# Token routing split in two sorting passes: quads 0 to 5 apart from quads 6 and 7, with eight halves of the shared expert inside the item loop

## The chip, the cores and the metric

The kernel runs on one core of a Trainium2 chip, in one launch. The metric is the device time of one execution in microseconds (us), the median over several runs. The trace is that of one profiled execution.

## The reference

The input has 16 x 256 = 4096 tokens of width 128, in float32. Two blocks follow one another, each with a layer norm ahead and a residual around it.

The first block is linear attention with 16 heads of width 8: `q` and `k` go through `elu + 1`, `kv` and the sum of `k` are formed over the 256 tokens of a sequence, `out = (q kv) / (q ksum + eps)`, then an output matrix and a bias.

The second block is a mixture of experts:

```
logits = x @ router.T;  top 2 of 16 experts;  gates = sigmoid(top values)
moe    = sum over the 2 chosen experts e: gate * (silu(x @ G_e) * (x @ U_e)) @ D_e     (inner width 128)
shared = (silu(x @ SG.T) * (x @ SU.T)) @ SD.T                                          (inner width 256)
out    = x + moe + shared
```

Each token is so computed by two experts (8192 token-expert pairs), and every token by the shared expert.

## The kernel before

**Attention, in quads.** The tokens are worked in 8 quads of 512 (`NQ`, `QTOK`). A pipeline of steps (`step` in each engine's block) runs the first norm, the attention, the second norm, the router and the ranking of several quads side by side. For each quad and chosen expert VectorE computes the row of a DRAM tensor `routed` to which the token's row is to go (`rows1` to `rows3`, L692 to L711). `routed` has a region of 4224 rows of 520 bytes for each expert; the rows of an expert stand one behind another in it, from row 128 of the region on.

**Scatter.** GpSimd writes the normed token rows into `routed` with indirect DMAs of 128 rows each (L383), 8 for each quad, 64 in all, in the order of the quads. It is the engine's only work up to the loop. Ahead of each region SyncE writes 128 zero rows (`t_still`, L320) at the start of the kernel, then fills the accumulator `Y` with zeros (L324, L327). Behind the last real row of each region 128 zero rows, the pads, are written once the counts of all quads are known: 8 regions by SyncE (L333) and 8 by ScalarE (L517), each as 128 packets of 520 bytes, at addresses read from `pad_at` (L858).

**Items.** The 8192 pairs sorted by expert make 64 blocks of 128 rows. A block that crosses from one expert to the next is worked once for each, so that there can be up to 64 + 15 = 79 items of one block and one expert (`MAX_ITEMS`). A table made on TensorE and VectorE after the last quad (L858 to L907, `t_table`) holds for each item its row in `routed`, its expert's weights and its place in `Y`. The loop runs `ITEMS` = 80 items always, in `TURNS` = 5 turns of `BODY` = 16: the first turn is written out (`body(0, True)`), the others are a hardware loop whose start reads the next 16 to 20 table entries into registers (the helper `values`, L302). A table entry behind the last real item gives zeros.

For an item SyncE loads 128 rows into `XS` (L354, L359, L343); TensorE transposes them (L1180) and the hidden rows of the item three before (L1183), multiplies by gate and up weights (L1189) and, for the item four before, by the down weights (L1197); ScalarE copies the transposes (L498) and computes silu (L502); VectorE multiplies (L830), adds the gated result to `Y` (L838) and adds the row number (L843). A completed block of `Y` is written by GpSimd to its tokens' places in the DRAM tensor `results` (L400), 64 indirect DMAs; each waits until the item that ends its block (or the block after it) has been added, by entries of `done`.

**Shared expert.** It is worked in 16 halves of 256 tokens (`HALVES`). On TensorE a half is `shared_gu` (gate and up, L1005) and `shared_d` (down, L1015), on ScalarE a silu of 512 columns (L508), on VectorE a product (`shared_h`, L849) and an addition to the residual (`shared_add`, L854). `AHEAD` = 7 halves stand ahead of the loop, 4 stand in the loop, one in each turn but the first, as matmuls put between those of the items (`piece_gu` L1204, `piece_d` L1209), and 5 stand behind it.

**End.** When all of `results` has been written, SyncE reads it back: six quads whole (L368) and the last two in four halves (L370). VectorE adds the two rows of each token to the residual (`total`, L958 and L960; `total_half`, L967 and L969), and ScalarE's queue stores each quad (L546, L549).

**Order ahead of the loop.** SyncE runs its instructions in program order: the pads, then waits for the scatters of all quads (the first 2 loads may go before the last quad's scatter, by `first_need`), for the table and for the pads, and then issues the 16 loads of the first turn.

## Time and profile before

| | |
|---|---|
| median of 3 runs | 241.89 us (240.18 to 243.39) |
| the profiled execution's own time | 242.57 us |
| its span from first to last instruction | 240.7 us |
| TensorE matmul busy | 212.1 us (88%) |
| TensorE weight load busy | 172.5 us (72%) |
| VectorE busy | 162.1 us (67%) |
| ScalarE busy | 128.2 us (53%) |
| GpSimd busy | 123.4 us (51%) |
| granted TensorE clock, mean | 0.98 of full |

The profile gives busy time of each engine, a chain of what released what, and a timeline. A share is a mean over stages that differ: attention up to about 103 us, then the end of the scatter and the table with shared halves, the item loop from about 124 to 212 us, and the end. TensorE is PE, its weight load PEld, VectorE DVE, ScalarE ACT, GpSimd POOL and SyncE SP; a trailing q is the queue of instructions that an engine's sequencer runs (register loads, DMA issues). Matmuls are pipelined, so the start of the next instruction tells more than the duration of one.

### The profile page before, as it was taken

What the parts mean: (1) busy time and instruction counts of PE and PEld (TensorE: products, weight loads), DVE (VectorE), ACT (ScalarE), POOL (GpSimd) and SP (SyncE); (2) the same over time, 40 slices, a digit from 0 to 9 for tenths busy, and PEclk for the clock granted to TensorE, in tenths of its full rate; (3) what the DMA queues carried; (4) which work ended last, traced back from release to release, by engine and by line L of the source; (5) the groups of instructions that cost most, each with busy time, mean ns of one, the idle gap of its engine ahead of it and who ended that gap; (6) DMA issues with size and microseconds to landing.
All of it is one profiled execution on the core that took longest, in us unless ns stands there. A gap on an engine that the chain in (4) does not pass through costs nothing.

```text
span 240.7 us, 5386 instructions
## 1 busy us (share of the span) xinstructions
PE 212.1 (88%) x1334; PEld 172.5 (72%) x1335; DVE 162.1 (67%) x759; ACT 128.2 (53%) x341; POOL 123.4 (51%) x132
## 2 busy tenths in 40 slices
PE   5989999999999889899959899989979979989920
PEld 2556777777777776468839888878968978968810
DVE  4786899989889858376415656546545645662796
ACT  2768897798695442611136655546546646542200
POOL 0000005777777777777603766757657657774000
PEclk9999999999999999999988999999999999999995
DMA  7999997211111111159324533433434433112998
GB/s 224 415 402 142 207 341 233 64 55 44 59 55 55 49 58 55 57 131 144 80 68 115 143 100 105 114 95 100 110 84 114 109 89 88 55 50 47 363 391 285
DMA packets 26842, 33.06 MB, mean 137 GB/s; under 512 B 4531, under 2 KB 21046, under 8 KB 26694
## 3 DMA queue, kind: packets, MB, share of 16 engines
q1 hardware_dynamic: 18934, 21.16, 31.3%
q0 software_dynamic: 4096, 8.46, 11.1%
q10 hardware_dynamic: 3792, 3.21, 4.8%
q8 instruction: 8, 0.13, 0.3%
q14 instruction: 12, 0.10, 0.1%
HBM read 15.74 MB, written 12.75 MB: 118 GB/s over the span
## 4 chain that ended last, share of the span: by engine, by line
PE 45%; issue 13%; DVE 12%; POOL 10%; DMA 9%; ACT 8%; SPq 2%; POOLq 1%; DVEq 0%; ACTq 0%
POOL routed L383 9%; PE pZ L1189 8%; PE pQ L1189 8%; PE pKVN L1045 4%; PE pKVN L1197 4%; DMA routed<-ZB,ROWS 4%; PE pN L1197 4%; PE pKVN L1204 3%; PE pT L1180 2%; PE pT L1183 2%; PE pN L1096 2%; PE pN L1183 2%; PE pN L1180 2%; PE pKV L1035 2%; DMA X<-x 2%
## 5 line engine op out<-in xcount | busy, mean ns | idle before, releaser
L383 POOL DMA_INDIRECT routed<-ZB,ROWS x64 | 61.7, 964 | 57.1 <-DVE ROWS L711 38.2
L400 POOL DMA_INDIRECT results<-Y x64 | 61.5, 960 | 39.1 <-DVE Y L843 23.9
L838 DVE SCALAR_TENSOR_TENSOR Y<-pN,XS,Y 128x128 f32 x40 | 14.0, 351 | 20.4 <-PE pN L1197 13.9
L498 ACT COPY attT<-pT 128x256 f32<-128x256 f32 (+1 forms) x42 | 15.2, 363 | 22.5 <-PE pT L1183 16.8
L1189 PE MATMUL pQ<-WF,attT 128*128 x80 | 25.5, 401 | 0.3 <-ACT attT L498 0.3
L838 DVE SCALAR_TENSOR_TENSOR Y<-pKVN,XS,Y 128x128 f32 x40 | 14.0, 350 | 17.3 <-PE pKVN L1197 17.1
L1189 PE MATMUL pZ<-WF,attT 128*128 x80 | 25.5, 401 | 0.0
L498 ACT COPY attT<-pN 128x256 f32<-128x256 f32 (+1 forms) x41 | 15.1, 368 | 12.1 <-PE pN L1183 11.7
L1180 PE MATMUL pT<-CN,XS 128*128 128x128 f32 x40 | 11.3, 284 | 7.2 <-issue 5.2
L1197 PEld LDWEIGHTS pKVN<-WF,attT 128*128 128x128 f32 x80 | 15.4, 194 | 2.2
L1197 PEld LDWEIGHTS pN<-WF,attT 128*128 128x128 f32 x80 | 15.2, 192 | 2.5 <-issue 0.4
L1197 PE MATMUL pKVN<-WF,attT 128*128 x80 | 15.7, 279 | 0.0
L1197 PE MATMUL pN<-WF,attT 128*128 x80 | 15.6, 276 | 0.2 <-ACT attT L498 0.2
L1045 PE MATMUL pKVN<-WA,XNT 128*128 128x256 f32 x64 | 15.6, 387 | 0.0
L426 ACT ACTIVATE XN<-X,a_rs 128x128 f32<-128x128 f32 x32 | 13.2, 486 | 3.1 <-DVE a_rs L594 3.1
L502 ACT ACTIVATE att<-pQ 128x128 f32<-128x128 f32 x40 | 11.1, 278 | 4.7 <-PE pQ L1189 2.8
L502 ACT ACTIVATE att<-pZ 128x128 f32<-128x128 f32 x40 | 11.2, 280 | 4.2 <-PE pZ L1189 2.3
L989 PE MATMUL pZ<-ones 128*128 128x512 bf16 x39 | 10.8, 422 | 2.8 <-DVE V L560 2.8
L1189 PEld LDWEIGHTS pQ<-WF,attT 128*128 128x128 f32 x80 | 12.3, 193 | 1.1 <-issue 0.6
L1045 PEld LDWEIGHTS pKVN<-WA,XNT 128*128 128x128 f32 x64 | 11.6, 190 | 1.9 <-ACT XNT L441 0.5
L830 DVE TENSOR_TENSOR att<-pZ,att 128x128 f32<-128x128 f32 x40 | 11.3, 281 | 2.5 <-ACT att L502 2.5
L830 DVE TENSOR_TENSOR att<-pQ,att 128x128 f32<-128x128 f32 x40 | 11.3, 282 | 2.5 <-ACT att L502 2.5
(192 smaller groups left out, 515.2 us busy)
## 6 DMA issues: line engine op xcount, KB each, us to landing
XS<-routed SPq DMA_DIRECT2D x80, 65.0 KB, 1.9
Y<-pad SPq DMA_DIRECT2D x1, 4160.0 KB, 27.4
WF<-w_ffn SPq DMA_DIRECT2D x1, 3456.0 KB, 14.4
ZB<-results SPq DMA_DIRECT2D x6, 512.0 KB, 6.1
X<-x SPq DMA_DIRECT2D x8, 256.0 KB, 5.4
routed<-pad SPq DMA_DIRECT2D x25, 65.0 KB, 13.0
out<-X ACTq DMA_DIRECT2D x6, 256.0 KB, 5.0
routed<-ZB,ROWS POOLq DMA_INDIRECT x64, 2.3
```

Source lines behind the costliest of these rows:

```text
L383: nc.gpsimd.indirect_dma_start(routed, bass.IndirectOffsetOnAxis(ap=ROWS[:, q, t, k:k + 1], axis=0), Z[:, q, t, k, :], None).then_inc(scat ...
L400: nc.gpsimd.indirect_dma_start(results, bass.IndirectOffsetOnAxis(ap=Y[:, b * YROW + D:b * YROW + D + 1].bitcast(U32), axis=0), Y[:, b * Y ...
L426: i = nc.scalar.activation(XN[:, q % 2, t, :], X[:, bass.ds(q * QTOK + t * D, D)], ACT.Identity, bias=a_rs[:, 5, bass.ds(q * QUAD + t, 1)] ...
L498: nc.scalar.copy(xhT[:, j % 2, a:b, :], pXH[j % 2][:, a:b, :]).then_inc(s_xhT, 1)
L502: nc.scalar.activation(sg[:, j % 2, :], pGU[j % 2][:, 0:EXP_DIM], ACT.Silu).then_inc(s_silu, 1)
L830: nc.vector.tensor_tensor(h[:, j % 2, :], pGU[j % 2][:, EXP_DIM:2 * EXP_DIM], sg[:, j % 2, :], ALU.mult).then_inc(s_h, 1)
L838: nc.vector.scalar_tensor_tensor(part, pY[j % 2], XS[:, j, D + 1:D + 2], part, ALU.mult, ALU.add).then_inc(s_y, 1)
L989: nc.tensor.matmul(bank[:, :], ones[:, :], ones[:, :].unsqueeze(1).to_broadcast([P, QUAD, P]), start=True, stop=True)
L1045: i = nc.tensor.matmul(pKVN[:, t, :], XNT[:, q % 2, t * P:(t + 1) * P], WA[:, W_KV:W_KV + 2 * D], start=True, stop=True)
L1180: i = nc.tensor.transpose(pXH[j % 2][:, 0, :], XS[:, j, 0:D], ident)
L1189: nc.tensor.matmul(pGU[j % 2][:, 0:2 * EXP_DIM], xhT[:, j % 2, 0, :], WF[:, bass.ds(w, 2 * EXP_DIM)], start=True, stop=True).then_inc(s_gu, 1)
L1197: nc.tensor.matmul(pY[j % 2], xhT[:, (j + 3) % 2, 1, :], WF[:, 2 * EXP_DIM:][:, bass.ds(w, D)], start=True, stop=True).then_inc(s_D, 1)
```

## The change

The quads are sorted in two passes, quads 0 to 5 and quads 6 and 7. `routed` has 32 regions and one more for zeros (each of 3200 rows), one for each pass and expert; pass 0 has 48 blocks, pass 1 has 16. There can be 64 + 31 = 95 items, so that `ITEMS` is 96 in 6 turns. `chosen_all` counts each pass by itself.

The pads of pass 0 take their addresses from a sum of one row, four small matmuls and one VectorE instruction in the step of quad 6; those of pass 1 follow after the last quad. All 32 are issued by SyncE, pass 0 first, each as 16 packets of 4160 bytes instead of 128 of 520; ScalarE issues none. The zeros ahead of the regions are 33 DMAs instead of 17. The first turn's loads wait for the scatters and pads of pass 0 and the table, not for those of pass 1, which the loads from the second turn on wait for. The chain `first_count`, `first_late`, `first_need` goes away. The table's column of weights is made by a product and a sum over 32 groups. GpSimd reads its `done` entries four at a time.

Of the shared halves 5 stand ahead of the loop, 8 in it (two in each of turns 1 to 3, one in turns 4 and 5, none in turn 0) and 3 behind it. The six quads of pass 0 are read back from `results` once their 48 blocks are written and the last load has been issued; the halves of quads 6 and 7 when the 16 blocks of pass 1 are written. VectorE's totals of quads 0 to 2 come first behind the loop, and ScalarE's queue stores quads between its silus.

The diff, cut, with its indentation reduced inside functions:

```
-REGION = TOKENS + P
+PASSES = 2
+GROUPS = PASSES * EXPERTS
+QPASS = 6
+REGION = QPASS * QTOK + P
...
 BLOCKS = PAIRS // P
-MAX_ITEMS = BLOCKS + EXPERTS - 1
+BPASS = QPASS * QUAD * TOP_K
+MAX_ITEMS = BLOCKS + GROUPS - 1
...
-AHEAD = 7
-PIECES = TURNS - 1
+AHEAD = 5
+PAIRED = 3
+PIECES = PAIRED + TURNS - 1
...
-FIRST = 2
-DONE_FIRST = 16
-DUE = {3: (0,), 2: (1,), 1: (2, 3)}
+FIRST = 4
+DONE_AT_ONCE = 4
+DUE = {4: (0, 1, 2), 3: (3,), 2: (4,), 1: (5,)}
...
+slots_of = {2: [{"gate": 0, "silu": 2, "up": 4, "product": 6, "down": 8, "add": 10},
+                {"gate": 9, "silu": 11, "up": 12, "product": 14, "down": 15, "add": 15}],
+            1: [{"gate": 1, "silu": 3, "up": 5, "product": 8, "down": 10, "add": 13}], 0: []}
+def pieces_of(it, count):
+    k = it * 2 - 2 if count == 2 else it + (PAIRED - 1)
+    return [(k + p, at) for p, at in enumerate(slots_of[count])]
 def banks_of(i):
...
-    for g in range(EXPERTS + 1):
+    for g in range(GROUPS + 1):
         sp.dma_start(routed[g * REGION:g * REGION + P, :].rearrange("(p r) c -> p r c", r=PAD_ROWS),
                      pad[0:P // PAD_ROWS, :, :]).then_inc(t_still, 16)
...
     sp.dma_start(Y[:, BLOCKS * YROW:], pad[:, 0, :]).then_inc(t_zero, 16)
-    sp.wait_ge(t_still, 16 * (EXPERTS + 1))
-    sp.wait_ge(t_pad, 2)
-    for at in values(sp, pad_at[0:1, 0:EXPERTS // 2], EXPERTS * REGION):
-        sp.dma_start(routed[bass.ds(at, P), :], pad[:, 0, :]).then_inc(t_pads, 16)
+    sp.wait_ge(t_still, 16 * (GROUPS + 1))
+    for p in range(PASSES):
+        sp.wait_ge(t_pad, 2 + p)
+        for at in values(sp, pad_at[0:1, p * EXPERTS:(p + 1) * EXPERTS], GROUPS * REGION):
...
-    sp.wait_ge(t_first, 4)
-    need = nc.values_load_multi_w_load_instructions(first_need[0:1, :], engines=(sp.engine,), min_val=1,
-                                                    max_val=2)[1]
-    sp.wait_ge(scat[0], 16 * QUAD * TOP_K * NQ // 2)
-    sp.wait_ge(scat[1], 16 * QUAD * TOP_K * (NQ // 2 - 1))
+    sp.wait_ge(scat[0], 16 * QUAD * TOP_K * QPASS)
+    sp.wait_ge(t_pads[0], 16 * EXPERTS)
     sp.wait_ge(t_table, 2)
-    at = values(sp, table[0:1, T_ROW, 0:FIRST], EXPERTS * REGION)
-    for j in range(FIRST):
-        sp.wait_ge(rows_in, need[j])
-        sp.dma_start(XS[:, j, :], routed[bass.ds(at[j], P), :]).then_inc(xs[j], 16)
-    at += values(sp, table[0:1, T_ROW, FIRST:BODY], EXPERTS * REGION)
-    sp.wait_ge(t_pads, 16 * EXPERTS)
-    sp.wait_ge(scat_last, 16 * QUAD * TOP_K)
-    for j in range(FIRST, BODY):
-        sp.dma_start(XS[:, j, :], routed[bass.ds(at[j], P), :]).then_inc(xs[j], 16)
+    for a, b in ((0, FIRST), (FIRST, BODY)):
+        at = values(sp, table[0:1, T_ROW, a:b], GROUPS * REGION)
+        for j in range(a, b):
+            sp.dma_start(XS[:, j, :], routed[bass.ds(at[j - a], P), :]).then_inc(xs[j], 16)
+    sp.wait_ge(scat[1], 16 * QUAD * TOP_K * (NQ - QPASS))
+    sp.wait_ge(t_pads[1], 16 * EXPERTS)
     with sp.Fori(1, TURNS) as it:
         load(it, rows(it))
-    for s_ in ysc:
-        sp.wait_ge(s_, 16 * BLOCKS // 4)
-    for q in range(WHOLE):
+    def results_of(q):
         sp.dma_start(YL[:, q, :].rearrange("p (b f) -> p b f", b=SPQ), res_v[q]).then_inc(yl[q], 16)
+    for s_ in ysc[0]:
+        sp.wait_ge(s_, 16 * BPASS // 4)
+    for q in range(QPASS):
+        results_of(q)
+    for s_ in ysc[1]:
+        sp.wait_ge(s_, 16 * (BLOCKS - BPASS) // 4)
     for i in range(2 * WHOLE, HALVES):
         sp.dma_start(YL[:, i // 2, (i % 2) * TOP_K * HALF:(i % 2 + 1) * TOP_K * HALF],
                      res_v[i // 2, :, i % 2, :]).then_inc(yh[i], 16)
...
                     routed, bass.IndirectOffsetOnAxis(ap=ROWS[:, q, t, k:k + 1], axis=0),
-                    Z[:, q, t, k, :], None).then_inc(scat[q % 2] if q < NQ - 1 else scat_last, 16)
+                    Z[:, q, t, k, :], None).then_inc(scat[q // QPASS], 16)
...
-    for part in (done[0:1, 0:DONE_FIRST], done[0:1, DONE_FIRST:]):
-        if need:
-            pool.wait_ge(t_pads, 16 * EXPERTS)
-            pool.wait_ge(scat_last, 16 * QUAD * TOP_K)
-            pool.sem_inc(rows_in, 1)
-        need += nc.values_load_multi_w_load_instructions(part, engines=(pool.engine,), min_val=1, max_val=ITEMS)[1]
...
         if b == 0 or b - 1 in LAST:
-            wait_apart(pool, s_acc, need[sum(a < b for a in LAST)])
+            k = sum(a < b for a in LAST)
+            if k == len(need):
+                need += nc.values_load_multi_w_load_instructions(
+                    done[0:1, k:k + DONE_AT_ONCE], engines=(pool.engine,), min_val=1, max_val=ITEMS)[1]
+            wait_apart(pool, s_acc, need[k])
...
     for i in range(AHEAD):
         shared(i)
-        if i == 2:
-            act.wait_ge(t_still, 16 * (EXPERTS + 1))
-            act.wait_ge(t_pad, 2)
-            for at in values(act, pad_at[0:1, EXPERTS // 2:], EXPERTS * REGION):
-                act.dma_start(routed[bass.ds(at, P), :], pad[:, 0, :]).then_inc(t_pads, 16)
...
+            for k, at in pieces_of(it, pieces):
+                if j == at["silu"]:
+                    act.wait_ge(h_gu, k + (AHEAD + 1))
+                    act.wait_ge(h_h, k + AHEAD)
+                    nc.scalar.activation(sh_s[0][:, 0:2 * WIDE], piece[:, 0:2 * WIDE], ACT.Silu).then_inc(h_silu, 1)
...
+    def store(q):
+        act.wait_ge(c_out, q + 1)
+        act.dma_start(out_v[q], quad(X1, q).rearrange("p (b f) -> p b f", b=SPQ)).then_inc(s_out, 16)
     for i in range(AFTER, HALVES):
         shared(i)
-    for q in range(WHOLE):
-        act.wait_ge(c_out, q + 1)
-        act.dma_start(out_v[q], quad(X1, q).rearrange("p (b f) -> p b f", b=SPQ)).then_inc(s_out, 16)
+        for q in DUE.get(HALVES - i + 1, ()):
+            store(q)
+    store(QPASS - 1)
     for i in range(2 * WHOLE, HALVES):
         act.wait_ge(c_out, i - WHOLE + 1)
         act.dma_start(out_v[i // 2, :, i % 2, :], X1[:, i * HALF:(i + 1) * HALF]).then_inc(s_out, 16)
...
+        if q == QPASS:
+            nc.vector.tensor_tensor(pad_at[0:1, 0:EXPERTS], pZ[0:1, 256:256 + EXPERTS],
+                                    CN[0:1, C_BASE:C_BASE + EXPERTS], ALU.add).then_inc(t_pad, 1)
...
     dve.wait_ge(t_cnt, 1)
-    nc.vector.tensor_tensor(pad_at[0:1, :], pZ[0:1, 256:256 + EXPERTS], CN[0:1, C_BASE:C_BASE + EXPERTS],
-                            ALU.add).then_inc(t_pad, 1)
-    nc.vector.tensor_copy(first_all[:, :], pZ[0:1, 256:273]).then_inc(t_first, 1)
-    nc.vector.tensor_copy(cnt_e[:, :], pZ[0:EXPERTS, 0:P]).then_inc(t_cnts, 1)
+    nc.vector.tensor_tensor(pad_at[0:1, EXPERTS:], pZ[0:1, 256 + EXPERTS:256 + GROUPS],
+                            CN[0:1, C_BASE + EXPERTS:C_BASE + GROUPS], ALU.add).then_inc(t_pad, 1)
+    nc.vector.tensor_copy(cnt_e[:, :], pZ[0:GROUPS, 0:P]).then_inc(t_cnts, 1)
...
+    nc.vector.tensor_tensor(before_w[:, :], before[:, :], CN[:, C_NEXT:C_NEXT + GROUPS], ALU.mult).then_inc(t_v, 1)
+    dve.wait_ge(t_v, 8)
+    nc.vector.tensor_reduce(table_f[:, T_EXP:T_EXP + 1], before_w[:, :], AX.X, ALU.add)
+    nc.vector.tensor_scalar(table_f[:, T_ROW:T_ROW + 1], item_r[:, 1:2], float(P), float(GROUPS * REGION),
...
+            for k, at in pieces_of(it, pieces):
+                if j == at["product"]:
+                    dve.wait_ge(h_up, k + 1)
+                    dve.wait_ge(h_silu, k + (AHEAD + 1))
+                    dve.wait_ge(h_d, k + AHEAD)
+                    nc.vector.tensor_tensor(sh_h[0][:, 0:2 * WIDE], piece[:, 0:2 * WIDE], sh_s[0][:, 0:2 * WIDE],
+                                            ALU.mult).then_inc(h_h, 1)
+                if j == at["add"]:
+                    dve.wait_ge(h_d, k + (AHEAD + 1))
+                    x1 = X1[:, bass.ds(k * WIDE + AHEAD * HALF, WIDE)]
+                    nc.vector.tensor_tensor(x1, pSD[:, 0:WIDE], x1, ALU.add).then_inc(h_add, 1)
+    body(0, True, 0)
+    with dve.Fori(1, PAIRED + 1) as it:
+        body(it, False, 2)
+    with dve.Fori(PAIRED + 1, TURNS) as it:
+        body(it, False, 1)
...
+    for q in DUE[HALVES - AFTER + 1]:
+        total(q)
     for i in range(AFTER, HALVES):
         shared_h(i)
         if i > AFTER:
             shared_add(i - 1)
         for q in DUE.get(HALVES - i, ()):
             total(q)
-    total(4)
-    total(5)
     shared_add(HALVES - 1)
...
+        if q == QPASS:
+            for t in range(QUAD):
+                i = nc.tensor.matmul(pZ[0:1, 256:256 + EXPERTS], ones[:, 0:1], chosen_all[:, t, 0, :],
+                                     start=(t == 0), stop=(t == QUAD - 1))
...
+                if j == at["gate"]:
+                    pe.wait_ge(h_h, k + AHEAD)
+                    piece_gu(k, 0, F_SG)
+                if j == at["gate"] + 1:
+                    piece_gu(k, 1, F_SG).then_inc(h_gu, 1)
+                if j == at["up"]:
+                    pe.wait_ge(h_silu, k + (AHEAD + 1))
+                    piece_gu(k, 0, F_SU)
+                if j == at["up"] + 1:
+                    piece_gu(k, 1, F_SU).then_inc(h_up, 1)
+                if j == at["down"]:
+                    pe.wait_ge(h_h, k + (AHEAD + 1))
+                    pe.wait_ge(h_add, k + AHEAD)
+                    for t in range(WIDE // P):
+                        i = piece_d(t)
+                    i.then_inc(h_d, 1)
...
     for t in range(QUAD):
-        nc.tensor.matmul(pZ[0:EXPERTS, 0:P], chosen_all[:, t, :], ones[:, :], start=(t == 0), stop=(t == QUAD - 1))
+        nc.tensor.matmul(pZ[0:GROUPS, 0:P], chosen_all[:, t, :, :].rearrange("p a e -> p (a e)"), ones[:, :],
+                         start=(t == 0), stop=(t == QUAD - 1))
     for t in range(QUAD):
-        i = nc.tensor.matmul(pZ[0:1, 256:256 + EXPERTS], ones[:, 0:1], chosen_all[:, t, :],
-                             start=(t == 0), stop=(t == QUAD - 1))
-    for t in range(QUAD):
-        i = nc.tensor.matmul(pZ[0:1, 272:272 + EXPERTS], ones[:, 0:1], chosen[:, t, :],
+        i = nc.tensor.matmul(pZ[0:1, 256:256 + GROUPS], ones[:, 0:1],
+                             chosen_all[:, t, :, :].rearrange("p a e -> p (a e)"),
                              start=(t == 0), stop=(t == QUAD - 1))
     i.then_inc(t_cnt, 1)
...
     pe.wait_ge(t_table, 2)
-    body(0, True)
-    with pe.Fori(1, TURNS) as it:
-        body(it, False)
+    body(0, True, 0)
+    with pe.Fori(1, PAIRED + 1) as it:
+        body(it, False, 2)
+    with pe.Fori(PAIRED + 1, TURNS) as it:
+        body(it, False, 1)
```

## Rows read from the trace of the kernel before

**Rows 1.** Stages: length; busy us (count) of PE, PEld, DVE, ACT, POOL; clock; DMA.

```profile
124.10:137.70 13.60, 13.59 (x79) 12.22 (x79) 7.44 (x35) 8.82 (x28) 5.92 (x7) 0.87 0.53 124
...
157.50:175.00 17.50, 17.50 (x112) 15.71 (x112) 10.61 (x50) 10.55 (x33) 11.35 (x13) 1.00 0.37 99
```

**Rows 2.** The chain of waits ahead of the loop: start us, us, what.

```profile
108.19 8.59 DMA routed<-ZB,ROWS
```

**Rows 3.** Timeline of TensorE ahead of the loop: start us, us, line, what.

```profile
111.83 1.05 PE L1015 MATMUL pKV<-WF,eq 128*128 128x128 f32 x8
...
120.63 0.30 PE L1180 MATMUL pT<-CN,XS 128*128 128x128 f32 x1 [0.49 <-issue]
...
124.11 0.33 PE L1180 MATMUL pT<-CN,XS 128*128 128x128 f32 x1 [2.05 <-DMA XS<-routed]
```

**Rows 4.** Timeline of GpSimd: the 48th and the last scatter.

```profile
98.07 0.96 POOL L383 DMA_INDIRECT routed<-ZB,ROWS  x1 [0.30 <-issue]
...
118.31 0.96 POOL L383 DMA_INDIRECT routed<-ZB,ROWS  x1 [0.30 <-issue]
```

**Rows 5.** Timeline of SyncE's queue: zeros, pads and the first turn's loads.

```profile
5.70 7.83 SPq L320 DMA_DIRECT2D routed<-pad  x17
...
104.53 4.03 SPq L333 DMA_DIRECT2D routed<-pad  x8
...
122.20 7.99 SPq L359 DMA_DIRECT2D XS<-routed  x14
```

**Rows 6.** Line L302, SyncE's register loads: ns min/median/max.

```profile
L302 SPq TENSOR_LOAD <-table x6: 470/980/3125, 116.8 to 183.1; - x6
```

**Rows 7.** Timeline of VectorE: rows of quad 6, addresses of the pads, table's end.

```profile
93.30 0.21 DVE L692 TENSOR_TENSOR slot<-pZ,CN 128x64 f32<-128x64 f32 x1
...
103.34 0.16 DVE L858 TENSOR_TENSOR pad_at<-pZ,CN 1x16 int32<-1x16 f32 x1 [0.67 <-PE pZ L1255]
...
109.27 0.66 DVE L907 CAST table<-pZ 1x128 int32<-1x128 f32 x3
```

**Rows 8.** Timeline of TensorE, a turn with one piece (L1204 and L1209).

```profile
157.50 0.33 PE L1180 MATMUL pT<-CN,XS 128*128 128x128 f32 x1 [1.24 <-issue]
...
158.52 0.27 PE L1180 MATMUL pN<-CN,XS 128*128 128x128 f32 x1
...
159.40 0.60 PE L1204 MATMUL pKVN<-ZT,WF 128*128 x2
159.83 0.27 PE L1180 MATMUL pT<-CN,XS 128*128 128x128 f32 x1
...
169.49 0.61 PE L1209 MATMUL pKV<-WF,eq 128*128 128x128 f32 x4
169.94 0.27 PE L1180 MATMUL pN<-CN,XS 128*128 128x128 f32 x1
...
176.26 0.33 PE L1180 MATMUL pT<-CN,XS 128*128 128x128 f32 x1 [1.22 <-issue]
```

**Rows 9.** Timeline of VectorE behind the loop.

```profile
216.00 0.15 DVE L843 TENSOR_TENSOR Y<-XS,Y 128x1 f32 x1
...
225.10 0.69 DVE L958 TENSOR_TENSOR X<-X,ZB 128x512 f32<-128x512 f32 x1 [0.93 <-DMA ZB<-results]
...
228.69 0.69 DVE L849 TENSOR_TENSOR ek<-pN,rk 128x512 f32<-128x512 f32 x1
229.29 0.42 DVE L854 TENSOR_TENSOR X<-pKV,X 128x256 f32<-128x256 f32 x1
229.62 0.68 DVE L958 TENSOR_TENSOR X<-X,ZB 128x512 f32<-128x512 f32 x1
...
230.95 0.69 DVE L958 TENSOR_TENSOR X<-X,ZB 128x512 f32<-128x512 f32 x1
...
235.27 0.42 DVE L967 TENSOR_TENSOR X<-X,ZB 128x256 f32<-128x256 f32 x1
...
236.06 0.42 DVE L967 TENSOR_TENSOR X<-X,ZB 128x256 f32<-128x256 f32 x1
```

More of the change, by code:

```diff
@@ L511, in _, with body @@
                 shared(i)
[L512 to L519 removed]
+            def body(it, first, pieces):
                 for j in range(BODY):
@@ L524, in body @@
                         silu(n - 1, (j - 1) % BODY)
[L525 to L533 removed]
+                    for k, at in pieces_of(it, pieces):
[4 more added lines that the diff above has]
+            body(0, True, 0)
+            with act.Fori(1, PAIRED + 1) as it:
+                body(it, False, 2)
+            with act.Fori(PAIRED + 1, TURNS) as it:
+                body(it, False, 1)
             for k in range(3):
@@ L917, in _, with body @@
             dve.wait_ge(t_zero, 32)
-            def body(it, first):
+            def body(it, first, pieces):
                 y = values(dve, table[0:1, T_Y, bass.ds(it * BODY, BODY)], BLOCKS * YROW)
@@ L1211, in piece_d, with body @@
                 return l
-            def body(it, first):
+            def body(it, first, pieces):
                 w = experts(it, BODY + WLEAD)
```

151 lines of the change are left out of this document (54 added, 97 removed).

## The prediction

> **What bounds the kernel now.** I read the stages of the loop first, then the chain of waits and the timelines around it. In the loop TensorE is the bound: it is busy for 17.50 of 17.50 us in a turn with a piece, where VectorE, ScalarE and GpSimd are busy for 10.6, 10.6 and 11.4 [rows 1]. What stands between the end of the attention and the loop is shown by the chain: a scatter issued at 108.19 took 8.59 us to land [rows 2]. TensorE starts item 0 at 120.63, then waits 2.05 us for the loads that stand behind the last scatter, and starts item 2 at 124.11 [rows 3]. GpSimd issues a scatter every 1.27 us and reaches the 64th at 118.31 [rows 4]: that is the bound, and the slow landing falls together with the pads of 520-byte packets [rows 5]. Behind the loop VectorE sits idle most of the time from 216.15 to 225.10, where the readback of `results` lands, and then works without a pause to the end [rows 9].
>
> So the change shortens two waits, at the start and at the end of the loop, and pays with TensorE work in a stage where TensorE has nothing to spare.
>
> **More items.** `ITEMS` goes from 80 to 96, whether or not all are real. An item costs TensorE 0.88 us (158.52 to 159.40), the first of a turn 1.02, and between turns it stands 1.22 us while registers are read [rows 8]. A turn without a piece is 15 x 0.88 + 1.02 + 1.22 = 15.4 us: **+15.4**. There is no cover for it, since no engine waits on anything else there. GpSimd's 64 scatters of results are the same in number and spread over a longer loop, so it can't become the bound.
>
> **More pieces in the loop.** A turn with one piece takes 176.26 - 157.50 = 18.76 us [rows 8], so a piece costs 18.76 - 15.4 = 3.3 us. Its own matmuls are 4 steps of 0.43 (159.40 to 159.83) and 2 of 0.45 (169.49 to 169.94), 2.6 us [rows 8]; the other 0.7 are small waits beside ScalarE's and VectorE's work for it. Four more pieces at 3.3: **+13.3**, between 10.5 (4 x 2.6) and 16.3. The upper end is for the paired turns: there the second piece has its down matmuls and its addition both in step 15, so VectorE must wait for the end of TensorE's turn before it reads its registers, and item products are queued behind that; I allow 1 us a turn for three turns, from the 1.22 us of the turn's gap. The nearest row is the turn with one piece, so I keep 3.3.
>
> The rule that speaks against a full TensorE: the Trainium skill, "Perfetto Trace Analysis", section "Identifying the Most-Contended Engine", holds that matmul busy time says little of the distance to the limit, and weight-load busy is to be read. Here weight loads are 15.71 of 17.50 us, 90%, so by the page 1.8 us a turn might be free; by it the sum would be lower, and that is the first rival.
>
> **Start of the loop.** The loads of turn 0 now need pass 0 alone. Its last scatter is the 48th, issued at 98.07 [rows 4], landed long before it is needed. The table is ready at 109.27 + 0.66 = 109.9 [rows 7]; wider groups, four matmuls and a VectorE product and sum are added around it, some 0.4 us, and three small `first_` instructions go. SyncE is what comes last. In its program order it issues 32 pads, where it and ScalarE issued 8 each. Addresses of pass 0 come with the rows of quad 6, at 93.5 [rows 7]; 16 register words take 1.0 (the median [rows 6]); an issue takes 0.46 (17 in 7.83) with this shape and 0.50 with an address from a register (8 in 4.03) [rows 5], so 0.55 with both; 94.5 + 16 x 0.55 = 103.3. Addresses of pass 1 come at 103.5 [rows 7], and 1.0 + 8.8 more ends at 113.3. Waits for what is long done, 4 words (0.5, the shortest load [rows 6]) and the first `XS` load follow: issued at 114.0, landed at about 115.9 (the load issued at 122.20 let TensorE start at 124.11 [rows 3, 5]). TensorE itself is through with half 2 at 112.7 [rows 3] and has two more down products of 0.9 and a product to wait for: about 114.8. It starts item 0 at 116.0. Before, item 2 began at 124.11, so that undisturbed items would have begun at 124.11 - 2 x 0.88 = 122.4. Gain: **-6.4**.
> Bounds: -7.6 if SyncE's issues are so short that TensorE's 114.8 decides; -3.5 if the 12 words behind the first four loads take the 3.1 us of the longest load [rows 6] and the fifth item waits. What is queued behind SyncE's pads is just the loads. Pass 1's last scatter lands at about 121.5; SyncE is by then still issuing turn 0 (16 x 0.5), and turn 1's first item isn't due before 131, so that wait costs nothing. The 16 extra zero transfers at the start (7.4 us of SyncE's queue [rows 5]) stand behind the input loads and only delay the zeroing of `Y`, which is needed at the loop. The pads' 4160-byte packets should end the 8.59 us landing [rows 2]; it is worth nothing now, as no scatter of that time is on the path.
>
> A second rule bears on this: the Trainium skill, "DMA: Bandwidth & Descriptors", section "Issuing engines are not separate DMA queues", says that spreading issues over engines saves only sequencer time, usually small beside the transfer. By it taking ScalarE's eight pads away would cost nothing and the sum would be 1.2 us lower; the rows price 8 issues at 4.03 us on the queue that decides.
>
> **End.** Before, VectorE's last item instruction ends at 216.15 and the span at 240.7: 24.5 us [rows 9]. Now six quads' results are read back during the last turn, when their 48 blocks are long written, so VectorE can begin at once. Its work: 6 totals of 1.33 (229.62 to 230.95), 4 half totals of 0.79 (235.27 to 236.06), 3 products of 0.60 and 3 additions of 0.33 (228.69, 229.29, 229.62) [rows 9]: 13.9 us. Then the last store, 2.3 (238.4, where the fourth half total ends, to 240.7). Beside it TensorE has three halves and results of the last block need some 9 us to be written and read back, both covered. 16.2 against 24.5: **-8.3**, between -9.3 (a little less work at pauses) and -5 (VectorE waits for silus that ScalarE's queue holds behind its stores). Two halves fewer ahead of the loop are worth nothing beyond what stands under the start.
>
> **The sum.** 240.7 - 6.4 + 15.4 + 13.3 - 8.3 = 254.7 us of span; 1.9 around the span as in the profiled execution, 256.6, which stood 0.7 above the median of the runs: **255.9 us**.
>
> **Rivals.**
> 1. Pieces cost nothing, because the loop's pace is set by the chain through ScalarE and VectorE and matmuls slip into TensorE's gaps (the page above, with 90% of weight-load time). Place: turns 1 to 5. Span 240.7 - 6.4 + 15.4 - 8.3 = 241.4, time 242.6: not slower. It would take an extra piece at under 1.1 us to come within 2%. Against it: the step with a gate matmul is longer by just that matmul, 0.43 us [rows 8]. Chance 0.05.
> 2. The light ends together: pieces at 2.6, start at TensorE's limit, 9.3 at the end: 240.7 - 7.6 + 15.4 + 10.5 - 9.3 = 249.7, time 250.9. This is the lower end of my forecast; below it 0.04.
> 3. The paired turns stall at their ends, or the first turn's loads come late: 240.7 - 3.5 + 15.4 + 16.3 - 5 = 263.9, time 265. For it: every handshake of a piece is nearer to its producer in the new order. Against it: VectorE has 7 us of slack in a turn [rows 1]. Chance of over 262: 0.09.
> 4. Something that no row shows makes it faster by over 2%, 0.02. The change can't skip the 16 items, whose number is a constant.
>
> The forecast itself, 250.5 to 262, has 0.80. Two per cent, about what a measurement of this kernel can tell from no change, is 237.1 to 246.7. Faster 0.02, within it 0.05, slower 0.93. The range of 250.5 to 262 leaves out rival 1 and the tail of rival 3.
>
> **What would show it.** After the change: item 0 on TensorE near 116, SyncE's last pad issue at about 113; turns of 15.4, three times 22.0, twice 18.8; TensorE's busy share in the paired turns near 1; VectorE's last item instruction near 238.5 and no idle time behind it, against the long wait for readback before; six readbacks issued from about 221 on. The prediction is wrong in sign if paired turns take under 17 us, and too low if they take 24 or if TensorE waits for loads in turn 0 or 1.

## The result, and the profile after

The changed kernel takes **261.69 us**, the median of 10 runs (261.18 to 262.56), where the kernel before, in 10 runs beside it, takes 240.54 (239.92 to 243.75). The ratio is **1.086** (95% interval 1.082 to 1.090): slower, as forecast, 5.8 us above the predicted 255.9 and just inside the range of 250.5 to 262 (the slowest of the 10 runs is outside it).

The two profiled executions are 242.57 (span 240.7) and 260.95 (span 259.1). Their difference is 18.4 us, less than the 21.2 of the medians, because the profiled execution of before stands 2.0 above its median and that of after 0.7 below its own. I split the 18.4 at two points, the first matmul of turn 1 on TensorE and VectorE's last item instruction:

| | before | after | difference | predicted |
|---|---|---|---|---|
| first matmul of turn 1 | 138.75 | 138.97 | +0.2 | -6.4 |
| from there to VectorE's last item instruction | 77.40 | 103.94 | +26.5 | +28.7 |
| from there to the end of the span | 24.5 | 16.2 | -8.4 | -8.3 |

So the end came out as forecast, the loop cost 2.2 us less than forecast, and the gain at the start, 6.4 us, did not come at all.

The timeline of SyncE's queue in the changed kernel (start us, us, what), which answers to [rows 5]:

```profile
5.68 30.07 SPq L334 DMA_DIRECT2D routed<-pad  x33
...
95.02 24.98 SPq L348 DMA_DIRECT2D routed<-pad  x32
121.25 9.98 SPq L367 DMA_DIRECT2D XS<-routed  x16
```

The 32 pads take SyncE 24.98 us, 0.78 each, and not 18 with the reads of their addresses. They end at 120.0, so that the first `XS` load goes out at 121.25 instead of 114.0. SyncE's instructions by line (duration ns min/median/max, first and last start) show the form that this takes:

```profile
L334 SPq DMA_DIRECT2D routed<-pad x33: 419/421/4564, 5.7 to 35.1; - x33
L348 SPq DMA_DIRECT2D routed<-pad x32: 314/341/1196, 95.0 to 119.7; - x32
L316 SPq TENSOR_LOAD <-pad_at x2: 1287/1859/2431, 93.5 to 106.2; - x2
```

The median issue is short, 0.34 us, but every few issues one takes up to 1.2. The zeros at the start of the kernel (L334) show the same: the first 17 of [rows 5] went out at 0.46 each, but here later ones take up to 4.56 us, while the input loads stand ahead of them in the same queue, and the last six, when those have landed, about 0.65 us each. That is the time of a transfer, 66.6 KB at some 100 GB/s, and not of an issue. The columns of the next view are those of [rows 1]; the last but one is the DMA engines' busy share:

```profile
20.00:26.00 6.00, 5.64 (x39) 4.30 (x38) 4.71 (x18) 5.26 (x12) 0.00 (x0) 1.00 0.96 101
112.00:116.00 4.00, 3.68 (x28) 3.26 (x26) 1.74 (x5) 0.60 (x1) 3.05 (x4) 1.00 0.97 138
116.00:120.00 4.00, 0.00 (x0) 0.00 (x0) 0.14 (x1) 0.00 (x0) 2.69 (x3) 1.00 0.97 138
123.18:138.97 15.79, 14.62 (x83) 12.64 (x84) 7.64 (x36) 9.67 (x31) 6.25 (x7) 0.88 0.51 123
138.97:159.34 20.37, 19.77 (x128) 17.84 (x129) 11.87 (x52) 10.96 (x34) 12.48 (x14) 1.00 0.38 100
159.34:180.58 21.24, 20.12 (x129) 17.86 (x129) 11.74 (x52) 10.96 (x34) 10.72 (x12) 1.00 0.31 84
180.58:201.71 21.13, 20.12 (x128) 17.86 (x129) 11.72 (x53) 10.96 (x34) 12.36 (x14) 1.00 0.35 91
201.71:221.79 20.08, 17.95 (x112) 15.83 (x113) 10.90 (x51) 10.67 (x33) 8.58 (x10) 1.00 0.33 84
```

At 20 to 26 us, where the zeros are nearly alone, the DMA engines are busy for 0.96 of the time and move only 101 GB/s; at 112 to 120 us, with the pads, 0.97 and 138. At such a rate one transfer of 66.6 KB takes 0.66 us (66.6 KB / 101 GB/s), longer than the 0.55 us at which I had priced its issue. I read this as a sequencer that runs ahead for a while and is then held to the engines' pace; the next experiments test what sets that pace. Beside the scatters it came to 0.78. TensorE does nothing from 116 to 120. Its timeline, which answers to [rows 3, 8] (in brackets the idle time before and what ended it):

```profile
123.18 0.48 PE L1194 MATMUL pT<-CN,XS 128*128 128x128 f32 x1 [7.50 <-DMA XS<-routed]
...
138.97 0.33 PE L1194 MATMUL pT<-CN,XS 128*128 128x128 f32 x1 [1.09 <-issue]
...
161.64 0.33 PE L1197 MATMUL pN<-CN,att 128*128 128x128 f32 x1 [0.60 <-DVE att L844]
...
182.89 0.33 PE L1197 MATMUL pN<-CN,att 128*128 128x128 f32 x1 [0.62 <-DVE att L844]
...
203.90 0.33 PE L1197 MATMUL pN<-CN,att 128*128 128x128 f32 x1 [0.90 <-DVE att L844]
```

Item 0 begins at 123.18 instead of 116.0, after 7.50 us of waiting for `XS`. The idle time costs twice: in turn 0 the granted clock is 0.88 on average, and the first matmul takes 0.48 us against 0.33 later, so this turn takes 15.79 us. The waits of 0.60 to 0.90 come in the turn that follows each paired one. The chain of waits shows their source (start us, us, what):

```profile
157.85 0.91 PE pKV L1223 x8
158.76 0.03 issue
158.78 0.08 DVEq L947
158.87 0.05 issue
158.91 0.07 DVE X L947
...
159.49 1.24 DVEq L316
...
161.30 0.29 DVE att L844
161.59 0.04 issue
161.64 0.33 PE pN L1197
```

(L1223 is the down matmul of a piece.) This is the stall that I had allowed for in the upper bound: the second piece's addition (L947) waits for the last matmuls of the turn (L1223), only then does VectorE read its registers (L316, 1.24 us), and `att` of the next turn, which TensorE needs, comes after that. Behind the loop, VectorE's timeline, answering to [rows 9]:

```profile
242.76 0.15 DVE L857 TENSOR_TENSOR Y<-XS,Y 128x1 f32 x1
242.82 0.69 DVE L967 TENSOR_TENSOR X<-X,ZB 128x512 f32<-128x512 f32 x1
...
256.54 0.42 DVE L978 TENSOR_TENSOR X<-X,ZB 128x256 f32<-128x256 f32 x1
```

From 242.76 to 256.96 it has no bracket, no idle time, where before it waited for the readback. The chain gives SyncE's queue 9% of the span, most of it L348:

```profile
PE 60%; SPq 9%; ACT 9%; DVE 9%; issue 9%; DVEq 2%; DMA 1%; ACTq 0%
```

### The profile page after: what moved, and what is told of

Its sections match the earlier page's. It is cut to its first block, busy times and chain, and to the rows that moved or that the text cites. A ratio compares the mean times of both kernels' runs of the same rounds, so it can differ in the third digit from the quotient of the medians.

```text
span 259.1 us, 5952 instructions
## 1 busy us (share of the span) xinstructions
PE 228.0 (88%) x1430; PEld 185.5 (72%) x1431; DVE 172.5 (67%) x805; ACT 137.2 (53%) x373; POOL 123.2 (48%) x132
## 4 chain that ended last, share of the span: by engine, by line
PE 60%; SPq 9%; ACT 9%; DVE 9%; issue 9%; DVEq 2%; DMA 1%; ACTq 0%
PE pQ L1203 9%; PE pZ L1203 8%; SPq L348 7%; PE pKVN L1218 5%; PE pKVN L1054 5%; PE pN L1211 4%; PE pZ L998 4%; PE pKVN L1211 4%; PE pKV L1223 3%; PE pN L1105 3%; PE pKV L1044 2%; PE pN L1197 2%; PE pT L1194 2%; PE pN L1194 2%; PE pT L1197 2%
## 5 line engine op out<-in xcount | busy, mean ns | idle before, releaser
L508 ACT COPY attT<-pT 128x256 f32<-128x256 f32 (+1 forms) x50 | 18.2, 364 | 31.9 <-PE pT L1197 21.0
L1203 PE MATMUL pQ<-WF,attT 128*128 x96 | 30.5, 400 | 0.0
L1203 PE MATMUL pZ<-WF,attT 128*128 x96 | 30.4, 399 | 0.0
L508 ACT COPY attT<-pN 128x256 f32<-128x256 f32 (+1 forms) x49 | 18.0, 367 | 21.8 <-PE pN L1197 20.8
L1211 PEld LDWEIGHTS pN<-WF,attT 128*128 128x128 f32 x96 | 18.1, 190 | 2.7 <-issue 0.3
L1218 PE MATMUL pKVN<-ZT,WF 128*128 x64 | 19.2, 382 | 0.0
L1211 PE MATMUL pN<-WF,attT 128*128 x96 | 18.6, 276 | 0.1
L1194 PEld LDWEIGHTS pT<-CN,XS 128*128 128x128 f32 x48 | 6.9, 145 | 13.0 <-DMA XS<-routed 7.7
L1197 PE MATMUL pN<-CN,att 128*128 128x128 f32 x48 | 13.5, 280 | 2.3 <-DVE att L844 2.1
L1203 PEld LDWEIGHTS pZ<-WF,attT 128*128 128x128 f32 x96 | 14.6, 192 | 0.7 <-issue 0.2
```

Source lines behind the costliest of these rows:

```text
L508: nc.scalar.copy(xhT[:, j % 2, a:b, :], pXH[j % 2][:, a:b, :]).then_inc(s_xhT, 1)
L1194: i = nc.tensor.transpose(pXH[j % 2][:, 0, :], XS[:, j, 0:D], ident)
L1197: i = nc.tensor.transpose(pXH[j % 2][:, 1, :], h[:, (j - 3) % 2, :], ident)
L1203: nc.tensor.matmul(pGU[j % 2][:, 0:2 * EXP_DIM], xhT[:, j % 2, 0, :], WF[:, bass.ds(w, 2 * EXP_DIM)], start=True, stop=True).then_inc(s_gu, 1)
L1211: nc.tensor.matmul(pY[j % 2], xhT[:, (j + 3) % 2, 1, :], WF[:, 2 * EXP_DIM:][:, bass.ds(w, D)], start=True, stop=True).then_inc(s_D, 1)
L1218: return nc.tensor.matmul(piece[:, f * WIDE:(f + 1) * WIDE], WF[:, w0 + f * P:w0 + (f + 1) * P], ZT[:, bass.ds(k * WIDE + AHEAD * HALF, WI ...
```

## The experiments

**The theories.** A: the pads hold SyncE up because their 4160-byte packets come out of partitions 0 to 15 alone and keep the DMA engines busy. B: it is the number of issues on one queue, whatever their shape (rival). For the loop, C: the end of a paired turn stalls on the second piece's addition; D: TensorE's work alone sets the length (rival). And the balance: that 16 more items cost a turn, whatever else changes. Ratios are to the kernel before, run on the same chip, with their 95% intervals. The medians of the kernel before in those sessions are 240.5 to 242.6 us, so that the difference between two versions of different sessions is sure to some 2 us only; what is split by place is read from the profiled executions.

### The pads' source over other partitions

```diff
-                                  pad[0:P // PAD_ROWS, :, :]).then_inc(t_pads[p], 16)
+                                  pad[0:7 * P // PAD_ROWS:7, :, :]).then_inc(t_pads[p], 16)
```

> The changed kernel; only the source of the 32 pads' zeros differs: 16 partitions in steps of 7 (0, 7, ... 105) instead of partitions 0 to 15. Packets stay 16 of 4160 bytes. Theory 1 (SyncE's issue of the pads, 95.0 to 120.0 us, is held back by the transfers, and these by their source: 16 neighbouring partitions give 97 to 106 GB/s, as for the zeros at the kernel's start): the issues fall to about 0.5 us each, the last near 113, the first item starts near 116 instead of 123.2, the time falls by 6 to 7 us to about 255. By the Trainium skill's page on SBUF partitions 0 to 15 reach 4 of 16 DMA ports and measure 104 GB/s; these 16 reach 14. Rival (packets of 4160 bytes or the descriptor work in themselves are slow, or the scatters hold them back): no change, 261 to 262.

A second run takes every eighth partition, `pad[0:P:8, :, :]`.

> The changed kernel with the pads' zeros read from 16 partitions in steps of 8 instead of 7. In steps of 7 the DMA engines' busy share during the pads fell from 0.97 to 0.45, but every issue took 0.51 us instead of a median of 0.34 with waits up to 1.2. Theory 1 (a source of neighbouring partitions holds the transfers back, and an odd step makes the issue itself dearer): issues of 0.33 to 0.42, last pad near 114, time 255 to 257. Theory 2 (any step makes the issue dearer): 0.51 again, 259 to 260. Theory 3 (the step doesn't matter, only packets of 4160 bytes do): share back near 0.9 or issues as in the changed kernel, 261.

Measured: 259.75 us, ratio 1.072 (1.066 to 1.079), with a step of 7; 260.54, 1.078 (1.068 to 1.088), with a step of 8. The DMA share in 112 to 116 us with a step of 7, and the issues of both:

```profile
112.00:116.00 4.00, 3.31 (x26) 2.92 (x25) 1.78 (x4) 0.60 (x1) 3.08 (x4) 1.00 0.47 155
...
L348 SPq DMA_DIRECT2D routed<-pad x32: 512/512/890, 94.6 to 118.5; - x32
```

```profile
L348 SPq DMA_DIRECT2D routed<-pad x32: 500/501/1162, 95.5 to 119.3; - x32
```

The engines are relieved, 0.47 of the time instead of 0.97, and still SyncE is no faster: the median issue went from 0.34 to 0.51 us, in 94.65 to 119.06. So the long issues, all but one (0.89), were traded for a longer ordinary one. With packets of the same size and number, the result shows A for the engines' share, and that with free engines the long issues end; for the time it shows nothing. Item 0 began at 121.55 and 122.35.

### The pads in 520-byte packets from all partitions, as before

```diff
-                     sp.dma_start(routed[bass.ds(at, P), :].rearrange("(p r) c -> p r c", r=PAD_ROWS),
-                                  pad[0:P // PAD_ROWS, :, :]).then_inc(t_pads[p], 16)
+                     sp.dma_start(routed[bass.ds(at, P), :], pad[:, 0, :]).then_inc(t_pads[p], 16)
```

> The changed kernel; only the shape of the 32 pads differs: each as 128 packets of 520 bytes, one from each partition, as before the change. Theory 1 (source partitions): issues at about 0.5 us, but 4096 packets instead of 512 load the DMA engines; start of the loop between 116 and 119, time 255 to 258. Rival A (large packets are slow in themselves): the same. Rival B (the number of bytes or the scatters beside them decide): no change, 261 to 262. Rival C (small packets are dearer, as the change's title suggests): slower than 262.

Measured: 255.01 us, ratio 1.054 (1.047 to 1.061). SyncE's issues and TensorE's first item, from two views of this kernel:

```profile
L348 SPq DMA_DIRECT2D routed<-pad x32: 332/332/501, 94.7 to 112.6; - x32
...
116.50 0.33 PE L1193 MATMUL pT<-CN,XS 128*128 128x128 f32 x1 [1.14 <-DMA XS<-routed]
```

With 8 times as many packets, 32 issues take 18.24 us and not 24.98, and item 0 begins at 116.50. B is out: the number of issues is the same. The shape of the packets and their source were worth 6.7 us between the medians. (The profiled execution, 253.16 us, is the fastest of its four.)

### The same with 2080-byte packets from partitions 0 to 31

```diff
+                     sp.dma_start(routed[bass.ds(at, P), :].rearrange("(p r) c -> p r c", r=4),
+                                  pad[0:P // 4, 0:4, :]).then_inc(t_pads[p], 16)
```

> The changed kernel; the 32 pads as 32 packets of 2080 bytes from partitions 0 to 31 instead of 16 of 4160 from 0 to 15. Theory 1 (the source partitions hold the transfers back: 32 neighbouring ones carry twice the rate of 16; without a step the issue stays at 0.34): share of the DMA engines about half of the changed kernel's 0.97, last pad issued near 113.5, item 0 near 117, time 254.5 to 256.5. Theory 2 (any descriptor shape with rows folded into a partition is dear to issue, as in steps of 7 and 8): issues at 0.5, 259 to 261. By the Trainium skill's SBUF page partitions 0 to 31 measure 189 GB/s against 104 for 0 to 15.

Measured: 252.98 us, ratio 1.048 (1.042 to 1.053), the fastest of all with 96 items.

```profile
L348 SPq DMA_DIRECT2D routed<-pad x32: 314/315/352, 95.5 to 113.1; - x32
...
112.00:116.00 4.00, 4.00 (x30) 3.67 (x28) 1.94 (x4) 0.60 (x1) 3.08 (x4) 1.00 0.63 158
...
116.68 0.30 PE L1194 MATMUL pT<-CN,XS 128*128 128x128 f32 x1 [0.52 <-DMA XS<-routed]
```

No issue takes over 0.35 us, the share is 0.63, and the start is the one forecast: last pad issued at 113.1, first load at 114.08, item 0 at 116.68. Turn 1 begins at 131.25, 7.7 us before that of the changed kernel and 7.5 before that of the kernel before. Twice the partitions, next to each other, are enough. The packets are half as long here too; that the partitions and not the length relieve the engines was shown by the stepped sources, whose packets kept 4160 bytes. The page "SBUF — State Buffer" of the Trainium skill, section "Door 1: The DMA port swizzle (why `[64,N]` ≈ `[32,N]`)", says that the number of ports behind its partitions sets a transfer's rate: 0 to 15 sit on 4 of 16 ports (it gives 104 GB/s, for 1 MiB), 0 to 31 on 8. The trace agrees with the first, 101 GB/s at a share of 0.96; of the second it shows only that the engines are no longer full.

### The kernel before, with its 16 pads in the large packets

```diff
-                sp.dma_start(routed[bass.ds(at, P), :], pad[:, 0, :]).then_inc(t_pads, 16)
+                sp.dma_start(routed[bass.ds(at, P), :].rearrange("(p r) c -> p r c", r=PAD_ROWS),
+                             pad[0:P // PAD_ROWS, :, :]).then_inc(t_pads, 16)
```

and likewise for ScalarE's eight.

> The kernel before with its 16 pads as 16 packets of 4160 bytes from partitions 0 to 15, nothing else changed. Theory 1 (these transfers run at about 100 GB/s, 0.63 us each, and fill the DMA engines): the pads of 104.5 us on end near 116 instead of with the slow scatter at 116.8; the loop's first loads wait for the 64th scatter until 121.6 anyway, so no change, 240 to 243. Rival (large packets hold up the scatters more than small ones did): the last scatter lands later and the time rises by 1 to 4 us. Rival (they relieve the scatters, which then stop gating the first loads): faster by up to 2 us.

Measured: 245.59 us, ratio 1.016 (1.005 to 1.028). I had expected no change and missed. ScalarE's instructions and then its timeline:

```profile
L518 ACTq DMA_DIRECT2D routed<-pad x8: 387/1158/1983, 105.8 to 115.3; - x8
```

```profile
105.75 10.50 ACTq L518 DMA_DIRECT2D routed<-pad  x8
116.36 0.60 ACT L509 ACTIVATE rk<-pKVN 128x512 f32<-128x512 f32 x1 [11.00 <-issue]
```

Two queues now issue against full engines: ScalarE's eight take 10.50 us instead of 3.87, one up to 1.98, and its silu of half 3 waits behind them until 116.36 instead of 109.44. TensorE, left without work until it comes, is at a granted clock of 0.50 (1.2 GHz) in 117 to 122 us and begins item 0 at 127.13. The large packets are a loss in the kernel before too, of 3 us between the medians and 1.6% by the ratio, though by another way: what they hold up is whatever stands behind the issue. The prediction's word that they "should end the 8.59 us landing" and are "worth nothing now" was wrong in both parts: the scatters issued in 100 to 120 us landed after 3.6 us at the median with either shape, and after 6.8 at most with the large packets against 6.2.

### The second piece one step earlier

```diff
-                         {"gate": 9, "silu": 11, "up": 12, "product": 14, "down": 15, "add": 15}],
+                         {"gate": 8, "silu": 10, "up": 11, "product": 13, "down": 14, "add": 15}],
```

> The changed kernel; in a turn with two pieces the second piece stands one step earlier (gate 8, silu 10, up 11, product 13, down 14, add 15). Theory (the item after each paired turn waits 0.9 us on TensorE because VectorE's addition in step 15 waits for the down matmuls of the same step and then reads its registers): the 0.9 us go three times, the time falls by 2 to 3 us. Rival (the register reads alone set the turn's gap): no change.

Measured: 258.74 us, ratio 1.070 (1.060 to 1.081), against 261.69 (1.086). The first matmuls of turns 1 to 5:

```profile
139.93 0.32 PE L1194 MATMUL pT<-CN,XS 128*128 128x128 f32 x1 [1.03 <-issue]
...
160.25 0.33 PE L1194 MATMUL pT<-CN,XS 128*128 128x128 f32 x1 [0.55 <-issue]
...
180.65 0.33 PE L1194 MATMUL pT<-CN,XS 128*128 128x128 f32 x1 [0.53 <-issue]
...
200.84 0.33 PE L1194 MATMUL pT<-CN,XS 128*128 128x128 f32 x1 [0.40 <-issue]
...
220.10 0.32 PE L1194 MATMUL pT<-CN,XS 128*128 128x128 f32 x1 [1.25 <-issue]
```

The paired turns take 20.3, 20.4 and 20.2, the waits for `att` after them are gone, and from turn 1 to VectorE's last item instruction it is 101.32 us instead of 103.94. C holds for 2.6 us; in what is left of a paired turn TensorE is busy but for some 0.6 us (19.77 of 20.37 in turn 1 of the changed kernel, which no stall precedes), as D has it.

With the 520-byte pads as well, the two mends together:

> The changed kernel with both mended: pads as 128 packets of 520 bytes and the second piece of a paired turn one step earlier. Theory (the two costs lie at different places and add up: -6.6 and -2.4 to -2.9): 252 to 253, still 4% above the kernel before, since 16 more items at 16.4 us for a turn stay. Rival (they overlap): 255.

Measured: 254.55 us, ratio 1.054 (1.048 to 1.060), no better than the 520-byte pads alone. The loop had its gain (101.25 from turn 1 to the last item), but item 0 began at 119.47 that time and not at 116.50, after 3.87 us without work for TensorE, and turn 0 took 16.93 us at a mean granted clock of 0.82 instead of 14.67 at 1.00. With 520-byte packets one issue took up to 1.39 us here and the start is not steady. Then one paired turn instead of three, `PAIRED = 1`, with six pieces in the loop and five halves behind it:

> The changed kernel with pads of 520 bytes (as in p520), the second piece one step earlier, and two pieces in turn 1 alone: 5 halves ahead of the loop, 6 in it, 5 behind it, and the totals spread between the last halves. Theory (a piece in the loop costs TensorE 2.6 us, a half behind it VectorE's 0.93, as VectorE bounds the end there): against p520 at 255.0: -1.8 to -2.7 for the turn ends, -5.2 for two pieces, +1.9 for two halves: 249 to 250.5. Rival (halves behind the loop cost TensorE's 2.6 too): 252 to 253.5.

Measured: 256.31 us, ratio 1.061 (1.051 to 1.071), a miss by some 6 us. Item 0 began at 119.86. The loop is 2.6 us shorter than with eight pieces (98.62), but behind it there are now 20.3 us and not 16.2: two more halves cost 4.1 there, and 2.6 in the loop.

### The kernel before with one more turn

```diff
-TURNS = -(-MAX_ITEMS // BODY)
+TURNS = -(-MAX_ITEMS // BODY) + 1
```

16 items more, none of them real, and one piece more in the loop; nothing else of the change.

> The kernel before with one more turn of the loop (TURNS 6): 16 more items, none of them real, and one more shared half in the loop, one fewer behind it. Theory (items and pieces cost their full TensorE time): the loop is longer by 15.4 + 2.6 to 3.3, 18 to 18.7. The real items are done a turn before the end, so that the readback of results is no longer waited for: the time from VectorE's last item instruction to the end falls from 24.5 to about 17.3 (6 totals of 1.33, 4 half totals of 0.79, 4 halves of 0.93, 2.3 for the last store). Together +11, about 251.5. Rival (items without real work are cheap, or the loop's pace isn't TensorE's): +5 or less, below 246.

Measured: 257.69 us, ratio 1.064 (1.057 to 1.070). Turn 1 begins at 136.57 and turn 2 at 155.32, 18.75 later; VectorE's last item instruction ends at 232.80:

```profile
136.57 0.32 PE L1180 MATMUL pT<-CN,XS 128*128 128x128 f32 x1 [1.01 <-issue]
...
155.32 0.33 PE L1180 MATMUL pT<-CN,XS 128*128 128x128 f32 x1 [1.25 <-issue]
```

From turn 1 to the last item it is 96.23 us, 18.8 more than the 77.40 of before: one whole turn with its piece. That confirms the largest term: 18.8 us where the prediction has 15.4 for the items and 3.3 for a piece. I had expected some 6 us less in all: I counted on an end of 17.3 us, since the readback would no longer be waited for, but it is still 21.6 us, with VectorE waiting 2.65 us for the first silu. So one more turn with its piece accounts for 15.5 us between the medians, more than two thirds of the 21.2.

### The kernel before without pieces

All pieces go out of the loop (`PIECES = 0`) and nine halves stand behind it, their totals spread over them:

```diff
-DUE = {3: (0,), 2: (1,), 1: (2, 3)}
+DUE = {5: (0,), 4: (1,), 3: (2,), 2: (3, 4), 1: (5,)}
```

> The kernel before without any shared half in the loop: 7 ahead, 9 behind it (AFTER = 7), and the totals put between the last halves. Theory (a piece costs TensorE 2.6 to 3.3 us wherever it stands, and behind the loop part of it is hidden by the 9 us wait for the readback): loop 10.5 to 13.3 us shorter; behind it TensorE needs 9 x 2.62 = 23.6, then an addition and 4 half totals, 3.5, and the store, 2.3, some 31 us against 24.5: together -4 to -7, 234 to 237. Rival (halves in the loop are nearly free, as they fill TensorE's gaps): the loop gets less than 4 us shorter and the end 6 longer: 242 or more.

Measured: 238.64 us, ratio **0.985** (0.977 to 0.993), faster than both kernels. Here a turn without a piece can be read, in the columns of [rows 1]:

```profile
136.10:152.61 16.51, 15.20 (x96) 13.64 (x97) 9.94 (x48) 10.40 (x32) 12.05 (x13) 1.00 0.46 123
152.61:168.83 16.22, 14.94 (x97) 13.66 (x97) 9.91 (x48) 10.41 (x32) 11.87 (x14) 1.00 0.43 114
168.83:185.30 16.47, 15.04 (x97) 13.65 (x97) 9.84 (x48) 10.40 (x32) 12.41 (x13) 1.00 0.43 117
```

The mean is 16.40 us, where I had worked out 15.4: without a piece the steps take 0.87 to 0.90 and 0.94 to 0.97 us by turns. So the first piece of a turn costs 18.75 - 16.40 = 2.35 us and not 3.3, and the second 20.30 - 18.75 = 1.55 (the mean of the three paired turns with the piece one step earlier). The loop is 9.7 us shorter, the end 31.7 instead of 24.5. Two variants, with `DUE = {6: (0,), 5: (1,), 4: (2,), 3: (3,), 2: (4,), 1: (5,)}`, and with two pieces, in turns 3 and 4 alone:

> The kernel before without shared halves in the loop, 9 behind it, with one total behind each of the last six halves instead of two behind the one before the last. Theory (of the 31.9 us of that end 1.2 are totals in front of the last half's product): 1 us less than nopieces: 237 to 238, 1.5 to 2.5% below the kernel before. Rival (the readback isn't there in time for the first total, or the end is TensorE's alone): the same as nopieces, 238.6.

> The kernel before with shared halves in the loop in turns 3 and 4 alone, 7 ahead and 7 behind. A turn was 16.4 us without and 18.75 with a piece, so the loop is 4.7 us shorter than before; behind it 2 more halves cost 2 x 1.85 by the end of nopieces (+7.4 for four), less where VectorE was waiting for the readback in any case. Theory (the first halves behind the loop are hidden by that 9 us wait, the later ones are not): +2 to +3.7, time 238.5 to 240. Rival (every half behind the loop costs the same): as halfway between before and nopieces, 240.4.

Measured: 238.31 us, ratio 0.986 (0.981 to 0.992), and 241.00, ratio 0.996 (0.992 to 1.000). The end is 30.9 us with the first and 27.8 with the second. A half behind the loop so costs 1.6 to 1.8 us, from (30.9 - 24.5) / 4 to (31.7 - 24.5) / 4, and as the first piece of a turn 2.35; only beside three halves did two more cost 2.05 each, in the run with one paired turn. In all these runs the totals were also spread in another way between the halves, and the kernel before was not run with that alone, so the costs behind the loop include what it brought. The kernel before is a little better without pieces, and the change put in more.

## Why the prediction was right in sign and low in size

**The sign** came from the two terms of the loop against the two ends, and the balance holds: a sixth turn, 18.8 us with its piece where it was isolated, against 8.4 at the end and, with mended pads, 7.5 at the start. 26.5 - 8.4 - 7.5 = 10.6 us, and the version with 2080-byte pads measured 11.0 above the kernel before (252.98 against 241.95): even mended it is 4.8% slower. Rival 1, pieces for nothing, fell: 2.35 and 1.55 us apiece (the limit that it names, under 1.1, is by its own numbers (246.7 - 242.6) / 4 = 1.0). But its page of the Trainium skill, "Perfetto Trace Analysis", section "Identifying the Most-Contended Engine", was partly right where I had let it go: a second piece's matmuls, 2.6 us [rows 8], lengthen the turn by 1.55, in which weight loads go from 15.7 [rows 1] to 17.84 us. TensorE's busy share of 1 in [rows 1] still had room for the rest.

**More items: +15.4 predicted, +16.4 measured.** The row of one step of 0.88 us was one of a turn with a piece; in a turn without, every other step takes 0.94 to 0.97.

**More pieces: +13.3 predicted, +10.1 found.** 26.5 less 16.4. It is made of three second pieces (4.65), one more first piece (2.35), the stall at the ends of paired turns (2.6) and 0.5 in turn 4, the one-piece turn behind the paired ones (19.26 us against 18.75, with the second piece one step earlier). The stall had its place right, and its size: I allowed 1 us a turn and took it into the upper bound only. What was wrong is the 3.3 for each piece. It was 18.76 less a turn that was 1.0 too short, and it priced the second piece of a turn like the first, where it costs 1.55. The errors of the two terms go against each other; their sum, 28.7 against 26.5, is off by 2.2.

**Start: -6.4 predicted, +0.2 found. This is the step that failed**, and in it one number: SyncE's issue at 0.55 us. I took it from 17 issues in 7.83 us and 8 in 4.03 [rows 5] and multiplied by 32, and the first of these rows is of a burst that ended before the engines held it back, the second of another packet. The transfers' own pace stood in the profile of before, in the stretch after the zeros' issue (columns as in [rows 1]), and I did not set it against the issue:

```profile
20.00:24.00 4.00, 3.89 (x24) 2.55 (x22) 3.05 (x11) 3.42 (x8) 0.00 (x0) 1.00 0.96 100
```

Engines busy for 0.96 at 100 GB/s say that 66.6 KB take 0.67 us. The lower bound of the gain, -3.5, looked at register words only and never at the pace of the engines. The second page of the Trainium skill that I named, "DMA: Bandwidth & Descriptors", section "Issuing engines are not separate DMA queues", has issue time "usually small relative to the DMA itself". For one DMA that holds here, 0.34 us against 3.2 from issue to landing, both medians of the 32 pads; but the 32 issues on one queue were the path for 25 us, because the transfers held them back. Also 1.29 and 2.43 us for the two register loads, against 1.0 each, took 1.7 of the 6.7 us by which the last issue was late. With the cause taken away (2080-byte packets) the same working is right within 0.7 us at its three points, 113.1, 114.08, 116.68, in part because errors cancel: pads go out 0.50 us apart and not 0.55, but SyncE starts on them 1.0 us later and each register load takes 1.28.

**End: -8.3 predicted, -8.4 found.** The readbacks went out at 228.57 instead of 221, which cost nothing, as they landed before 242.8.

**The range** held the time at its upper edge, and by luck: the loop came out 2.2 us shorter than forecast and the start 6.6 worse. With the loop as forecast, 261.69 + 2.2 = 263.9 is outside. Rival 3 had the two things that happened, late loads and stalls, but priced the loads' at 2.9 us, less than half of the 6.6 that came.

**What stays open.** Why an issue with a stepped row of partitions takes 0.50 to 0.51 us where one with neighbouring partitions takes 0.32 to 0.34; the run-to-run difference of 3 us at the start with 520-byte packets, in which single issues of 0.9 to 1.4 us occur although the engines are not full (0.55 of 103 to 105.5 us around the one of 1.39); and why the one-piece turn behind the paired ones takes 19.3 us with the earlier piece, not 18.75. That a sequencer is held once some number of its transfers is under way is my reading of the long issues; no run varied that number.

## What to carry to other kernels

Price an issue on a queue twice: by the sequencer's time for one, and by the time that one transfer takes at the rate at which its source can be read; in the long bursts here the larger held. Look at the partitions of a small constant's source before making its packets larger: 32 neighbouring ones were the best here. And before work is moved under a loop that its bound engine fills, compare what a unit costs there with what it costs outside, place by place. As the first piece of a turn a half cost 2.35 us inside and 1.6 to 1.8 outside, a loss; as the second piece 1.55, and beside three halves 2.05 outside, a gain, which the stall at the turn's end took back until the piece stood one step earlier.
